# Two of eight FFN chunks convolved by TensorE on four tiles, and a re-dealt last batch

**Profiler page.** The page is one execution under the profiler, slowest core; times in us unless marked ns, Lnnn a source line. Parts: engine busy times, 40 slices in busy tenths (PEclk is TensorE's granted clock), DMA queues, the critical chain, the costliest instruction groups (busy, mean ns, idle before and its releaser), DMA issues.

```text
span 253.1 us, 4258 instructions
## 1 busy us (share of the span) xinstructions
PE 234.8 (93%) x1383; PEld 152.7 (60%) x1391; DVE 219.4 (87%) x384; ACT 208.1 (82%) x362; POOL 172.6 (68%) x162
## 2 busy tenths in 40 slices
PE   7988899999999999999999778989899898998984
PEld 4743487777777777478666344555545555464863
DVE  3888889897878787495899899999999999999976
ACT  4665865868687878899999999999999999999720
POOL 5044524588989896797658968768579584877950
PEclk9999999999999999999999999999999999999999
DMA  6900000004040404004012040040202002020144
GB/s 184 383 2 3 1 0 3 1 0 85 0 84 3 84 0 85 0 1 83 3 37 46 3 85 0 0 83 4 83 0 74 13 0 83 3 83 0 36 135 166
DMA packets 22230, 12.26 MB, mean 48 GB/s; under 512 B 17232, under 2 KB 21584, under 8 KB 21952
## 3 DMA queue, kind: packets, MB, share of 16 engines
q1 hardware_dynamic: 22208, 11.99, 17.5%
HBM read 3.60 MB, written 4.19 MB: 31 GB/s over the span
## 4 chain that ended last, share of the span: by engine, by line
PE 38%; DVE 29%; ACT 19%; issue 9%; POOL 2%; DMA 1%; ACTq 0%; DVEq 0%; SPq 0%; another core or an unknown queue 0%
DVE r L1440 11%; PE bank L421 10%; PE bank L518 9%; ACT hid L856 5%; PE bank L398 4%; ACT xn L743 4%; ACT pre L832 4%; PE bank L570 3%; PE bank L541 2%; DVE pre L1420 2%; DVE stats L1300 2%; POOL st L1078 2%; PE bank L419 2%; DVE bank L1268 2%; DVE hid_q L1482 1%
## 5 line engine op out<-in xcount | busy, mean ns | idle before, releaser
L518 PE MATMUL bank<-xs_t,w1t 128*128 128x512 f16 x256 | 60.9, 379 | 1.1 <-ACT hid L864 0.9
L1430 DVE SCALAR_TENSOR_TENSOR pre<-bank,cws,pre 128x511 f32<-128x511 f32 x56 | 39.9, 740 | 4.0 <-ACT pre L832 3.6
L1131 POOL TENSOR_TENSOR pre<-pre,wa 128x511 f32<-128x511 f32 x24 | 30.0, 1273 | 19.5 <-DVE pre L1430 19.5
L832 ACT ACTIVATE pre<-bank,cb,cws 128x512 f32<-128x512 f32 x56 | 42.6, 794 | 0.7
L518 PEld LDWEIGHTS bank<-xs_t,w1t 128*128 128x128 f16 x256 | 24.0, 98 | 30.4 <-issue 4.8
L1071 POOL TENSOR_TENSOR hid<-hid,count 128x1024 f32<-128x1024 f32 x15 | 35.1, 2357 | 7.4 <-ACT hid L721 7.4
L1440 DVE TENSOR_REDUCE r<-hid 128x512 f32<-128x4096 f32 x8 | 35.4, 4419 | 0.3 <-issue 0.3
L398 PEld LDWEIGHTS bank<-v_blk,hid 128*128 128x128 f32 x256 | 31.0, 192 | 4.9 <-DVE y_norm L1288 3.4
L856 ACT ACTIVATE hid<-pre 128x1024 f32<-128x1024 f32 (+1 forms) x32 | 33.7, 1052 | 0.3 <-POOL pre L1131 0.3
L421 PE MATMUL bank<-wp,y_t 128*128 128x256 f32 x128 | 32.0, 380 | 0.0
L398 PE MATMUL bank<-v_blk,hid 128*128 128x68 f32 x256 | 31.4, 274 | 0.5 <-DVE y_norm L1288 0.3
(11 more groups left out here) (165 smaller groups left out, 494.7 us busy)
## 6 DMA issues: line engine op xcount, KB each, us to landing
out<-h SPq DMA_DIRECT2D x7, 512.0 KB, 2.9
hid<-in_w SPq DMA_DIRECT2D x2, 1024.0 KB, 7.7
wa<-in_w_attn SPq DMA_DIRECT2D x1, 768.0 KB, 4.6
wp<-in_w_proj SPq DMA_DIRECT2D x1, 256.0 KB, 8.9
out<-h SPq DMA_DIRECT2D x1, 256.0 KB, 2.1
out<-h SPq DMA_DIRECT2D x2, 128.0 KB, 2.0
shared<-in_emb SPq DMA_DIRECT2D x1, 128.0 KB, 2.1
r<-in_ck SPq DMA_DIRECT2D x2, 64.0 KB, 2.0
```

What stands on the lines that cost most here:

```text
L518: mm = nc.tensor.matmul(bank[c % 4][:, :], w1t[:, j, c * P:(c + 1) * P], xs_t[:, b, a, :, j, :], start=(j == 0 and a == 0), stop=(j == DC ...
L832: nc.scalar.activation(pre[:, c % 4, :], bank[c % 4][:, :], ACT.Identity, bias=cb[:, c:c + 1], scale=cws[:, c, 1:2]).then_inc(tap_mid[c], 1)
L1131: nc.gpsimd.tensor_tensor(pre[:, c % 4, 1:T], pre[:, c % 4, 1:T], side[SIDE.index(c)][:, 1:T], ALU.add).then_inc(side_added[c], 1)
L1430: V.scalar_tensor_tensor(pre[:, c % 4, 0:T - 1], bank[c % 4][:, 1:T], cws[:, c, 2:3], pre[:, c % 4, 0:T - 1], ALU.mult, ALU.add).then_inc( ...
```

**Starting point.**

| what | value |
|---|---|
| time, median of 3 runs (lowest to highest) | 254.5 us (254.38 to 254.64) |
| the profiled execution: its time, its span | 254.88 us, 253.1 us |
| busy, share of the span: TensorE, VectorE, ScalarE, GpSimd | 93%, 87%, 82%, 68% |
| busy from 210 to 220 us of the span, in the same order | 9.29, 9.78, 9.71, 6.02 us |
| chain that ended last: TensorE, VectorE, ScalarE, issue, GpSimd | 38%, 29%, 19%, 9%, 2% |
| granted TensorE clock | 1.00 throughout |

**Computes.**

```python
def act_quant(x):
    scale = 127.0 / jnp.clip(jnp.max(jnp.abs(x), axis=-1, keepdims=True), 1e-05)
    return jnp.clip(jnp.round(x * scale), -128, 127) / scale
def depthwise_conv1d(x_bcl, w, b):
    y = jax.lax.conv_general_dilated(x_bcl, w, window_strides=(1,), padding=[(1, 1)],
        dimension_numbers=('NCH', 'OIH', 'NCH'), feature_group_count=x_bcl.shape[1])
    return y + b[None, :, None]
h = bit_linear(x, w1)                                   # 256 -> 1024
h = depthwise_conv1d(h.transpose(0, 2, 1), conv_w, conv_b).transpose(0, 2, 1)
return bit_linear(jax.nn.silu(h), w2)                   # act_quant again, 1024 -> 256
```

**Modification.** The change makes chunks 6 and 7 both TensorE's: ScalarE copies both to SBUF, the diagonals are cut into 64 x 64 blocks, and each tap takes four fp32 matmuls, one on each quadrant of the array (12 matmuls in place of 3, half as tall and half as wide). ScalarE's two taps, GpSimd's add and VectorE's add for chunk 6 are gone, and its silu reads PSUM by itself. Chunk 2 of the next batch is expanded after the first half of a contraction, since its bank now holds a convolved chunk. In the last batch GpSimd rounds chunks 0 and 1 by token tile, from a second copy of the scales, and VectorE rounds six chunks in place of eight; the batch ahead of it is added to the residual in two halves, and the second half is stored from ScalarE's queue. The host reorders 256 rows of `w2` and the bias to match the blocks.

```diff
--- before.py
+++ after.py
@@ -24,16 +24,10 @@
 QH = P // L
 GROUPS = B // QH
 SC = H // QH
-VC = HC - 1
+VC = HC - 2
 POOL_PAIR = 0
-SIDE = (2, 3, 4, 5, 6)
+SIDE = (2, 3, 4, 5)
 PLAIN = (0, 1)
-
-
-def on_side(b, c):
-
-    return c in SIDE and (b, c) != (B - 1, VC - 1)
-
 EMB_SCALE = 0.15
 LN_EPS = 1e-5
 QMAX = 127.0
@@ -197,13 +191,12 @@
         hid_q = [y_norm[:, :, :, :].rearrange("p r t d -> p (r t d)").bitcast(F16).rearrange("p (c t) -> p c t", t=T),
                  sb("hid_q", [P, HC, T], F16)[:, :, :]]
         o_copy = [sb("o_copy", [P, TT, D], F32), shared]
-        tap_diag = sb("tap_diag", [P, 3, P], F32)
-
-        p_copy = k_blk[:, :, :, :].rearrange("p c h l -> p (c h l)")
+        tap_diag = sb("tap_diag", [P, 2, 3, 64], F32)
+
+        p_copy = [marks[:, :, :].rearrange("p g t -> p (g t)").bitcast(F32), k_blk[:, :, :, :].rearrange("p c h l -> p (c h l)")]
         pre = sb("pre", [P, 4, T], F32)
         side = [wa[:, :, :].rearrange("p c d -> p (c d)")[:, n * T:(n + 1) * T] for n in range(3)]
-        side += [r2[:, :], marks[:, :, :].rearrange("p g t -> p (g t)").bitcast(F32),
-                 counts[:, :, :].rearrange("p g t -> p (g t)").bitcast(F32)]
+        side += [r2[:, :]]
         top = r1[:, :]
         ht = sb("ht", [P, 2, 5, TT], F32)
...
@@ -276,12 +269,14 @@
             store(3)
             store(B - 4)
             store(B - 3)
-            store(B - 2)
+            sp.wait_ge(s["out_ready"], B - 1)
+            sp.dma_start(out[B - 2, 0:2 * P, :].rearrange("(t p) d -> p t d", p=P),
+                         h1[:, B - 2, 0:2, :]).then_inc(s["out_done"], 16)
             for t, n in ((0, 2), (2, 1), (3, 1)):
                 sp.wait_ge(s["last_out"], t + n)
                 sp.dma_start(out[B - 1, t * P:(t + n) * P, :].rearrange("(t p) d -> p t d", p=P),
                              h1[:, B - 1, t:t + n, :]).then_inc(s["out_done"], 16)
-            sp.wait_ge(s["out_done"], 16 * (B + 2))
+            sp.wait_ge(s["out_done"], 16 * (B + 3))
         @block.tensor
@@ -507,8 +502,8 @@
                         pe.wait_ge(s["exp_ready"], SC * B)
                         pe.wait_ge(s["row_max_ready"], TT * B)
                 n, before = (c - 4, b) if c >= 4 else (c + 4, b - 1)
-                if n == VC:
-                    wait(pe, s["silu_last"], before + 1)
+                if n >= VC:
+                    wait(pe, s["silu_last"], 2 * before + n - VC + 1)
                 else:
                     wait(pe, tap_right[n], before + 1)
                     if n in SIDE:
@@ -522,14 +517,18 @@
             def convolve(b):
-                pe.wait_ge(s["p_copied"], b + 1)
+                pe.wait_ge(s["p_copied"], 2 * b + 2)
                 if b == 0:
-                    pe.wait_ge(s["conv_ready"], 4)
-                o = bank[VC % 4]
-                nc.tensor.matmul(o[:, :], tap_diag[:, 1, :], p_copy[:, :], start=True, stop=False)
-                nc.tensor.matmul(o[:, 1:T], tap_diag[:, 0, :], p_copy[:, 0:T - 1], start=False, stop=False)
-                nc.tensor.matmul(o[:, 0:T - 1], tap_diag[:, 2, :], p_copy[:, 1:T],
-                                 start=False, stop=True).then_inc(s["conv_psum"], 1)
+                    pe.wait_ge(s["conv_ready"], 3)
+                for k in (1, 0, 2):
+                    o_cols, p_cols = ((1, T), (0, T), (0, T - 1))[k], ((0, T - 1), (0, T), (1, T))[k]
+                    for n in range(2):
+                        for h in range(2):
+                            rows = slice(64 * h, 64 * (h + 1))
+                            mm = nc.tensor.matmul(bank[VC % 4 + h][64 * n:64 * (n + 1), slice(*o_cols)],
+                                                  tap_diag[rows, n, k, :], p_copy[n][rows, slice(*p_cols)],
+                                                  start=(k == 1), stop=(k == 2))
+                mm.then_inc(s["conv_psum"], 1)
             def turn_top(b):
@@ -549,6 +548,13 @@
                 for t in range(TT):
                     mm = nc.tensor.transpose(bank[5][:, t * P:(t + 1) * P], ht[:, r, 3, t:t + 1].broadcast_to([P, P]), ident)
                 mm.then_inc(s["hs_psum"], 1)
+
+            def spread_again(b, r):
+
+                pe.wait_ge(s["hs_chain"], 2 * b + 2)
+                for t in range(TT):
+                    mm = nc.tensor.transpose(bank[4][:, t * P:(t + 1) * P], ht[:, r, 3, t:t + 1].broadcast_to([P, P]), ident)
+                mm.then_inc(s["hs_again"], 1)
             def rounded(r, c, t):
@@ -574,9 +580,12 @@
             def contract_last(t):
                 pe.wait_ge(s["hid_rounded"], 3 * (B - 1) + t + 1)
-                for c in range(HC):
-                    mm = nc.tensor.matmul(bank[t][:, 0:D], hid_q[(B - 1) % 2][:, c, t * P:(t + 1) * P], w2t[:, c, :],
-                                          start=(c == 0), stop=(c == HC - 1))
+                for n in range(HC):
+                    c = (n + 2) % HC
+                    if c == 2 * POOL_PAIR:
+                        pe.wait_ge(s["pool_rounded"], B + t)
+                    mm = nc.tensor.matmul(bank[t][:, 0:D], rounded((B - 1) % 2, c, t), w2t[:, c, :],
+                                          start=(n == 0), stop=(n == HC - 1))
                 mm.then_inc(s["last_psum"], 1)
             def feed(i, par):
@@ -585,7 +594,7 @@
                 if live[-1]:
                     contract(i - 1, 1 - par, 0)
                 if live[2]:
-                    for c in range(3, 6):
+                    for c in range(2, 6):
                         expand(i + 2, c)
                 if live[-1]:
                     contract(i - 1, 1 - par, 1)
@@ -604,7 +613,6 @@
                     convolve(i + 2)
                 if live[3]:
                     expand(i + 3, 1)
-                    expand(i + 3, 2)
             gather_values(B - 2, 0, 0)
             for c in range(SC):
...
@@ -655,12 +662,13 @@
             contract(B - 2, 0, 0)
             contract(B - 2, 0, 1)
             turn_top(B - 1)
-            pe.wait_ge(s["silu_last"], B)
+            pe.wait_ge(s["silu_last"], 2 * B)
             pe.wait_ge(tap_right[4], B)
             pe.wait_ge(side_ready[4], B)
             keep_warm(8, bank[0])
             spread_scale(B - 1, 1)
-            keep_warm(8, bank[0])
+            spread_again(B - 1, 1)
+            keep_warm(3, bank[0])
             for t in range(TT):
                 contract_last(t)
@@ -828,47 +836,52 @@
                 if b == 0:
                     act.wait_ge(s["conv_ready"], 1)
                 act.wait_ge(p_psum[c], b + 1)
-                wait(act, silu_ready[(c // 2 + 2) % 4], b + c // 4)
+                wait(act, silu_ready[(2, 1, 0)[c // 2]], b + c // 4)
                 nc.scalar.activation(pre[:, c % 4, :], bank[c % 4][:, :], ACT.Identity, bias=cb[:, c:c + 1],
                                      scale=cws[:, c, 1:2]).then_inc(tap_mid[c], 1)
-            def copy_last(b):
-
-                act.wait_ge(p_psum[VC], b + 1)
+            def copy_chunk(b, n):
+
+                act.wait_ge(p_psum[VC + n], b + 1)
                 wait(act, s["conv_psum"], b)
-                nc.scalar.activation(p_copy[:, :], bank[VC % 4][:, :], ACT.Copy).then_inc(s["p_copied"], 1)
+                nc.scalar.activation(p_copy[n], bank[VC % 4 + n][:, :], ACT.Copy).then_inc(s["p_copied"], 1)
             def silu(b, r, q):
                 if b < 2:
                     act.wait_ge(s["y_psum"], TT * (B - 1 + b))
                     act.wait_ge(s["wq_ready"], 2)
-                for c in range(2 * q, min(2 * q + 2, VC)):
+                for c in (2 * q, 2 * q + 1):
                     act.wait_ge(tap_right[c], b + 1)
-                    if on_side(b, c):
+                    if c in SIDE:
                         act.wait_ge(side_added[c], b + 1)
                 if q == POOL_PAIR:
                     wait(act, s["pool_rounded"], b - 1)
                 else:
                     wait(act, s["hid_rounded"], 3 * (b - 2) + q + (q < POOL_PAIR))
                 k = 2 * (q % 2)
-                n = min(2, VC - 2 * q)
-                nc.scalar.activation(pair(r, q)[:, 0:n, :], pre[:, k:k + n, :], ACT.Silu).then_inc(silu_ready[q], 1)
-
-            def silu_last(b, r):
+                nc.scalar.activation(pair(r, q)[:, :, :], pre[:, k:k + 2, :], ACT.Silu).then_inc(silu_ready[q], 1)
+
+            def silu_last(b, r, n):
                 if b < 2:
                     act.wait_ge(s["wq_ready"], 2)
                 act.wait_ge(s["conv_psum"], b + 1)
                 wait(act, s["hid_rounded"], 3 * (b - 2) + 3)
-                nc.scalar.activation(pair(r, HC // 2 - 1)[:, 1, :], bank[VC % 4][:, :], ACT.Silu,
-                                     bias=cb[:, VC:HC]).then_inc(s["silu_last"], 1)
+                nc.scalar.activation(pair(r, HC // 2 - 1)[:, n, :], bank[VC % 4 + n][:, :], ACT.Silu,
+                                     bias=cb[:, VC + n:VC + n + 1]).then_inc(s["silu_last"], 1)
             def copy_scale(b):
```

(124 more changed lines are left out.)

**Predicted.** VectorE, ScalarE and TensorE nearly full, and an equally long path through GpSimd's adds, were taken to bound the 15.12 us pass. 254.5 - 0.5 (first batches, last reduction) - 0.7 (rounding) - 0.1 (loop) + 0.1 (store) = 253.3 us, range 252.2 to 262.5.

**Outcome.** New time over old: 1.0064, so slower.

The changed kernel takes 256.12 us (median of 4 runs, 256.04 to 256.27) against 254.5 us (also 4 runs, 254.38 to 254.64). The ratio is 1.0064, 95% interval 1.0047 to 1.0081: slower by 1.6 us. The profiled execution took 256.04 us with a span of 254.3 us. The profiled one of before took 254.88 us, 0.4 us above its median, so the two spans differ by 1.2 us only.

What follows compares the result with a forecast made beforehand.

Steps and rivals of the forecast that it cites:

- None of it changes.: Loop: the path reduction, chunk 2's right tap, four GpSimd adds, silu, middle tap stays as is, so 0.1 us or less gained.
- The sum: Whole kernel: 254.5 - 0.5 - 0.7 - 0.1 + 0.1, or 253.3 us.
- That the loop would gain almost nothing from less work: Loop: VectorE loses about 0.7 us and ScalarE about 0.8 us a pass, but a pass shortens 0.1 us or less.
- The 0.5 us expected from the first batches and the earlier last reduction: First batches, where ScalarE is full, and the earlier last reduction: about 0.5 us gained in all.
- 0.7 us from quicker rounding: Last batch: a tile costs about 0.9 us in place of 1.15, so the last contraction ends some 0.7 us earlier.
- 0.1 us in the sum (0.2 us at most) for the stores: End: the half store behind the last contraction may give back 0.2 us; the sum adds 0.1.
- The doubt about TensorE: Convolution: 2.6 us as before if four quadrant matmuls run side by side; slower by over 0.2% given chance 0.40.
- The way to a slower kernel that the prediction gave: Convolution: only two quadrants overlap, 5.2 us; TensorE's pass grows from about 13.8 to 16.4 us, time near 262 us.

**Why the prediction was wrong.**

The forecast was 253.3 us, faster, with a range of 252.2 to 262.5; the kernel took 256.12 us.

**The main cause.** Making a second chunk's convolution TensorE's keeps that chunk's PSUM bank occupied until its silu has read it. The diff therefore expands the next batch's chunk 2, which uses the bank, after half a contraction, where it was expanded directly behind chunk 1, and ScalarE waits 0.6 us for it in every pass. The delay goes round a ring: ScalarE's middle tap of chunk 4, VectorE's right tap, TensorE's expansion of the next chunk 0, the convolution, chunk 1, half a contraction, and chunk 2 again, with TensorE busy without a gap from the convolution on. A pass grows from 15.12 to 15.35 us. At the end the same delay, with one more copy before the last convolution, starts TensorE's last 64 matmuls of older batches 1.6 us later (236.39 against 234.80), and they hold up the last batch's turn. With nothing changed but ScalarE's order, so that it copies out a contraction's half while chunk 2 is being expanded, passes took 15.11 us, the 64 matmuls began at 235.16, and the kernel took 254.79 us, 1.3 us less.

ScalarE's wait is one link of this ring and not a price by itself. With a third of the quadrant matmuls left out from the third batch on, ScalarE still waited 0.52 us for chunk 2, now held by the silu that reads the bank, but passes took 15.17 us and the kernel 254.56 us, 0.2 us above the kernel before beside it. Either link, shortened, brings back most of the loss.

**"None of it changes."** This was the step that failed. The prediction named a second path through a pass (reduction, right tap, four GpSimd adds, silu, middle tap; 15.12 us) and took its length as given. The path was found rightly, but the diff moves chunk 2's expansion, which feeds it, and so the pass came to 15.35 us. The sum asked who has less to do, not who gets its input later. The adds' stretch went from 3.73 to 3.89 us, since VectorE was late with one of their inputs.

**That the loop would gain almost nothing from less work** (0.1 us or less a pass, of which the sum took 0.1 us in all) was right about the floor of a pass. With ScalarE's wait gone, VectorE, ScalarE and GpSimd all have less to do than before, and a pass still takes 15.11 us. But the floor is not GpSimd alone: with two of its four adds cut to 32 columns as well, a pass took 15.03 us, held by the chunk that TensorE expands behind the convolution.

**The 0.5 us expected from the first batches and the earlier last reduction** did not come. The second reduction began 0.6 us earlier than before (147.84 against 148.47), the third 0.1 us earlier (163.62 against 163.74), and the last 0.8 us later.

**The end.** Expected were 0.7 us from quicker rounding, less 0.1 us in the sum (0.2 us at most) for the stores. The rounding part did better: put into the kernel before by itself, the new end had its last result 0.92 us earlier. The stores gave back 0.6 us of it: ScalarE's 256 KB leave among the last pieces, and the 128 KB pieces then land in 2.4 us in place of 2.0. An estimate agrees: at the 350 GB/s or so that the stores move in both kernels, 256 KB more at the end are 0.75 us. That run took 254.36 us against 254.65, so where a gain of 0.6 us was expected, 0.3 us came, with an interval from nothing to 0.5. The convolution part by itself, with the end of the kernel before, took 256.63 us.

**TensorE's end was left out of the sum.** In the kernel before, the chain of work that ended last already showed 64 matmuls that finished within 0.1 us of the last reduction (241.79 against 241.75):

```profile
234.80 6.99 PE bank L570 x64
```

There was no slack: whatever delays the last convolution delays the end. In the changed kernel they finish 0.9 us after the reduction.

**The doubt about TensorE** had the wrong mechanism. The way to a slower kernel that the prediction gave, ending near 262 us, was that the two halves of an fp32 matmul would use one quadrant one after the other and only two quadrants overlap, so that a convolution would take 5.2 us. That did not happen; that 256.12 us lie inside the range, whose upper end was set by this doubt, is luck. A convolution takes 2.73 us between neighbours' starts for 12 quadrant matmuls, where 3 full ones took 2.57, and the expansion before it holds its place 0.95 us in place of 0.86: 0.26 us more a pass. The Trainium skill, page "TensorEngine Tiling (Array Packing)", section Key Properties, says that a change of tiling mode drains TensorE; these 0.09 and 0.16 us agree with it, though no run here separates a drain from the quadrant matmuls' own cost. A wait for ScalarE's copies is not what makes the 0.95 us: with ScalarE's order swapped the copies were done 0.4 us before the convolution, and it was 0.95 us all the same. The 0.26 us alone did not lengthen a pass either, since they are in that kernel's 15.11 us too; they count where the ring is the limit.

What stays open: how much of the 0.26 us is the change of mode, and whether the put-off expansion could be placed so that the convolution part gains at all. With ScalarE's order swapped the kernel is level with the one before, 254.79 against 254.65 us.

**What to carry to other kernels.**

When work moves to another engine, follow the buffer that it now occupies: ask which later step wanted that buffer, and who waits for that step. Where several engines are nearly full, look for the ring that closes on itself from one pass to the next, and price every step of it that moves, also those that only change place; here relieving the fullest engines brought nothing, since a second and a third path stood within 0.1 us. And look at what an in-order engine still has in its queue when the last chain comes to need it.

**What the runs showed of the hardware.**

- Four 64 x 64 quadrants of TensorE run fp32 matmuls side by side: 24 instructions in 2.73 us. By an estimate from the full diagonals, whose two instructions take 0.86 us, they would take 10.3 us one after the other, 3.8 times as long. The Trainium skill, page "TensorE: Matmul & The Clock Gate", Part 3, says that matmuls on different tiles run concurrently; the trace agrees, for fp32 and its two halves as well.
- With one tap left out everywhere, a gap of 2.33 us in TensorE's work around 145 us was followed by a granted clock of 0.55 and 0.60 over 4 us in the profiled execution; a gap of 1.58 us at the same place in the changed kernel was followed by a granted clock of 1.00. Leaving out 0.9 us of TensorE's work thus cost 1.5 us there. Five of ten executions of that kernel show such a fall in their mean granted clock (0.992 or 0.993) and took 255.25 to 255.78 us; the other five took 254.03 to 255.23.
- A second queue brought no bandwidth: with the new end put into the kernel before, the last stores on two queues together moved 323 to 374 GB/s in full slices of the DMA view, one queue alone before 323 to 364.
